# A state-space layer in a vision tower: order of GpSimd's work, the last two units, and unread products at W_out

## The edit

GpSimd adds the skip (and diagonal) behind six pairs instead of three. Units 30 and 31 are summed by VectorE into one, and TensorE adds that sum instead of the two. GpSimd's subtractions for the experts' weights wait until both gates of the Mamba block have been written (`y_out` is 2). Between the two sets' products at W_out, TensorE makes five products of 512 columns into a free bank, which nothing reads.

```diff
@@ TensorE, state_space
                     pooled(2 * j, (2,))
-                single(30)
                 pooled(28, (0, 1, 2))
-                single(31)
+                pe.wait_ge(S["prod"], UNITS + 1)
+                add(UNITS - 1)
                 for p in SETS:
+                    if p:
+                        keep_busy(5, len(ACC) + CT)
                     pe.wait_ge(S["y_out"], p + 1)
@@ VectorE, state_space
                 for i in range(21, UNITS):
                     weigh(i)
+                a, b = unit[(UNITS - 1) % NUB], unit[(UNITS - 2) % NUB]
+                dve.wait_ge(*did.latest())
+                tt(a, a, b, ALU.add).then_inc(*did("prod"))
                 gate(0)
                 finish(1)
                 gate(1)
@@ GpSimd
-                for j in POOLED[:3]:
+                for j in POOLED[:6]:
                     sum_pair(j)
                 for p in SETS:
                     pool.wait_ge(S["g0_used"], p + 1)
                     pool.wait_ge(S["res_silu"], 2 + DIT + MP * (p + 1))
                     y = channels(yb, p)
                     pool.tensor_tensor(y, y, channels(skip, p), ALU.add).then_inc(*did("du_done"))
-                for j in POOLED[3:]:
+                for j in POOLED[6:]:
                     sum_pair(j)
 
             def experts():
 
+                pool.wait_ge(S["y_out"], len(SETS))
                 for e in range(NE):
```

## The program it belongs to

```python
# _s6_forward, reduced to what the change touches
deltaA   = exp(delta * A)                     # decay, per channel and state n (16 states)
deltaB_u = (delta * u) * B
h_t = deltaA_t * h_{t-1} + deltaB_u_t;  y_t = sum_n h_t[n] * C_t[n]
y = y + u * D_param                           # the skip
y = y * silu(res)
out = y @ W_out
# then: h = layernorm(h + out); gate = h @ Wr; 8 experts, two per token
```

## Baseline

| | before |
|---|---|
| time, median of 3 (lowest to highest) | 600.71 us (598.76 to 601.65) |
| the profiled execution: its own time, its span | 597.8 us, 595.8 us |
| busy: TensorE, VectorE, ScalarE, GpSimd | 505.1, 385.5, 257.7, 138.1 us |
| mean granted clock of TensorE | 0.952 |
| granted clock 208 to 220, 220 to 228, 228 to 238, 238 to 245, 245 to 252 us | 1.00, 1.00, 0.83, 0.51, 1.00 |
| VectorE's weighing (128x1280), 32 of them | 1.48 us each |
| layer norm's scaling (VectorE, 128x320, both operands in SBUF), at 236.31 us, GpSimd idle | 0.49 us |
| experts' subtraction (VectorE, 128x320, both operands in SBUF), mean of 24, GpSimd splitting | 1.00 us |

### One profiled run, no edit

How to read it: one execution, slowest core, us unless ns; L and a number is a source line. 1 busy time by engine, 2 the same in 40 slices (tenths; PEclk the granted TensorE clock), 3 DMA queues, 4 the chain that set the end, 5 groups by cost and what they waited for, 6 DMA issues and landing times.

```text
span 595.8 us, 7484 instructions
## 1 busy us (share of the span) xinstructions
PE 505.1 (85%) x2834; PEld 392.7 (66%) x2834; DVE 385.5 (65%) x682; ACT 257.7 (43%) x455; POOL 138.1 (23%) x96
## 2 busy tenths in 40 slices
PE   2999998889878795899999054999986999999996
PEld 1566543765435453899998043887763787899995
DVE  1366779455877965677657967477548565765563
ACT  2352422137998541355633310153355544644431
POOL 0271000001595691077721001800000041000000
PEclk9999999899999998799999585999999999999999
DMA  9840000025000009800003000000097000000000
GB/s 291 284 171 0 2 1 0 1 99 219 1 0 1 1 12 417 360 2 1 2 1 142 0 0 1 1 2 1 1 378 338 1 2 0 1 1 1 1 1 22
DMA packets 5682, 41.08 MB, mean 69 GB/s; under 512 B 596, under 2 KB 1632, under 8 KB 4240
## 3 DMA queue, kind: packets, MB, share of 16 engines
q1 hardware_dynamic: 5648, 40.61, 17.5%
HBM read 40.28 MB, written 0.33 MB: 68 GB/s over the span
## 4 chain that ended last, share of the span: by engine, by line
PE 64%; DVE 22%; ACT 4%; issue 3%; POOL 3%; DMA 2%; SPq 1%; POOLq 0%; DVEq 0%; ACTq 0%
PE bank L526 20%; PE bank L555 8%; PE bank L557 8%; PE bank L556 8%; PE bank L817 5%; DVE SCR L1342 2%; DMA PAT<-in_patches 2%; PE bank L644 2%; PE bank L583 1%; PE bank L630 1%; DVE BIG L1342 1%; DVE PAT L1634 1%; PE bank L631 1%; PE bank L632 1%; DVE SCR L1620 1%
## 5 line engine op out<-in xcount | busy, mean ns | idle before, releaser
L2648 POOL TENSOR_TENSOR BIG_R<-BIG,WTOK_R 128x768 fp32r<-128x768 f32 x24 | 46.6, 1960 | 42.3 <-ACT WTOK_R L2247 42.3
L526 PE MATMUL bank<-H,PAT 128*128 128x160 f32 (+1 forms) x288 | 43.8, 313 | 2.2 <-issue 0.9
L526 PEld LDWEIGHTS bank<-H,PAT 128*128 128x128 f32 (+1 forms) x288 | 41.5, 197 | 4.9 <-issue 2.6
L555 PE MATMUL bank<-PAT_R,BIG_R 128*128 128x320 f32 x128 | 39.6, 309 | 0.0
L2147 ACT ACTIVATE SQ<-ZX 128x320 f32<-128x320 f32 x14 | 6.6, 469 | 60.3 <-DVE ZX L1380 60.0
L555 PE MATMUL bank<-WTOK_R,BIG_R 128*128 128x320 f32 x96 | 31.7, 330 | 0.4 <-DVE SCR L1692 0.4
L1620 DVE TENSOR_TENSOR SCR<-SCR,bank 128x1280 f32<-128x1280 f32 x18 | 26.0, 1484 | 8.0 <-PE bank L800 7.9
L526 PE MATMUL bank<-WTOK,BIG 128*128 128x512 f32 x72 | 31.1, 592 | 0.0
L556 PE MATMUL bank<-WTOK_R 128*128 128x320 f32 x96 | 30.7, 320 | 0.0
L557 PE MATMUL bank<-WTOK_R 128*128 128x320 f32 x96 | 30.6, 319 | 0.0
L2299 ACT ACTIVATE SCR<-PAT 128x640 f32<-128x640 f32 x36 | 26.8, 826 | 8.2 <-PE bank L817 8.2
(11 more groups left out here) (422 smaller groups left out, 1379.4 us busy)
## 6 DMA issues: line engine op xcount, KB each, us to landing
BIG<-in_w_exp SPq DMA_DIRECT2D x2, 4608.0 KB, 13.4
BIG<-in_w_fh SPq DMA_DIRECT2D x2, 4096.0 KB, 23.2
PAT<-in_patches SPq DMA_DIRECT2D x16, 256.0 KB
PAT<-in_w_l SPq DMA_DIRECT2D x1, 4096.0 KB, 15.9
WTOK<-in_w_tok SPq DMA_DIRECT2D x1, 2304.0 KB, 15.1
PAT<-in_w_l SPq DMA_DIRECT2D x1, 2192.0 KB, 7.8
WMAM<-in_w_mam SPq DMA_DIRECT2D x1, 2048.0 KB, 18.2
WTOK<-in_w_f SPq DMA_DIRECT2D x1, 2048.0 KB, 7.8
```

Source lines behind the costliest of these rows:

```text
L526: ins = pe.matmul(out, w[:, k, m0:m1], x[:, k] if xs is None else xs(k), start=(k == 0), stop=(k == tiles - 1))
L555: pe.matmul(out, wl, x, start=(first and k == 0), stop=False)
L2648: pool.tensor_tensor(BIG_R[:, c], BIG[:, c], exact(exp_hi[e % 2][:, at:at + PART]), ALU.subtract).then_inc(*did("w_lo"))
```

## On the chip

The kernel now needs 0.56% less time.

| | before | changed |
|---|---|---|
| time, median of 12 (lowest to highest) | 600.42 us (598.02 to 601.65) | 596.47 us (593.59 to 601.38) |
| ratio to before, 95% interval | | 0.9944 (0.9917 to 0.9971) |
| span of the profiled execution | 595.8 us | 594.3 us |
| mean granted clock of TensorE | 0.952 | 0.948 |

The kernel became faster by 0.56%, with an interval of 0.3 to 0.8%: 3.4 us by the ratio, 3.95 us by the medians.

What follows compares the result with a forecast made beforehand. VectorE's 32 weighing products set the Mamba stage's pace, unless TensorE waits for a pair GpSimd sums; TensorE's additions bound the second finish's start. Terms -4 - 1.8 - 2.6 - 0.2 + 2 = -6.6, so 594.1 us, range 590.0 to 598.7.

Steps and rivals of the forecast that it cites:

- skip additions: Mamba stage, pair of units 8 and 9: behind six pairs, VectorE's 4.33 us stall goes; -4.3 us, about 4 kept.
- last two units: Mamba stage's end: summing units 30 and 31 on VectorE takes one TensorE addition from before the second finish; -1.8 us.
- held splits: Second finish's four additions, 4.80 us under GpSimd's splits: -2.6 us; layer norm and splitting of x beside them: about +2.
- unread products: Before the second W_out products: 1.7 us gained by keeping the clock, 1.5 lost by running over; near -0.2 us.
- The clock at the experts' start: Experts' start: half clock, 0.51 over 238 to 245 us, left as it is, with no term in the sum.

## Afterwards

### Why the prediction came out right in direction, with too large a gain

The change measured 0.9944 of the time before, 3.4 us less; the prediction was 6.6 us less, at 594.1 us, with a range from 590.0 to 598.7 us that holds the measured 596.47.

**Main cause.** The time comes from the stretch in which the Mamba units are weighed and summed, by two parts. Moving GpSimd's skip additions behind six pairs lets the fourth pair be summed in time: unit 13 starts 1.70 us sooner where TensorE has full clock (25.26 us after the first weighing with the old order in the changed kernel, 23.56 with the new), and the kernel before with this part alone took 0.9969 of its time (0.9944 to 0.9994), 1.9 us. Summing the last two units on VectorE takes one addition off TensorE: the second finish starts 5.07 us after the last weighing instead of 6.60 with that part undone, 1.53 us. Together 3.2 us. The other two parts, the held splits and the unread products, change the way from the second finish to the experts only from 19.08 to 18.92 us. The 1.53 us rest on traces alone: with this part undone the kernel took 0.9934 of the time before, an interval (0.9908 to 0.996) that cannot show them.

These terms add up to 3.4 us, which is also the measured gain, but that they meet is partly luck. The two profiled executions lie 4.14 us apart up to the end of the experts: the kernel before has 1.43 us more of half clock in front of unit 13, and the changed kernel loses 0.68 us more at the experts' start. The interval of the measured gain runs from 1.7 to 5.0 us.

**The skip additions: right mechanism, wrong size.** The prediction took the 4.33 us that VectorE idled before unit 13 for the cost of the order and expected to keep 4. Between the two profiled executions it was 3.13 us (26.69 to 23.56). Three things were in the 4.33: 1.7 us of order; 1.4 us of half clock, at which TensorE ran the additions of the fourth pair (granted clock 0.87 and 0.78 there); and 1.2 us that stay with any order, since TensorE spreads unit 13's operand only after it has added the fourth pair, which GpSimd cannot finish sooner than 2.9 us after its units are weighed (1.17 to 1.19 us of idle time in all but one of the kernels with the new order, the exception having a half-clock spell ahead of it). Most of the 1.2 us were counted as won without a reason. Whether the half clock belongs to the order is not shown: it came within a microsecond of the end of TensorE's 2.72 us of waiting for the fourth pair, so the wait may have brought it, and the one other trace with the old order had its half clock earlier, from about 168 to 172 us, and waited only 1.16 us. This is the term that was mis-sized: 4 us forecast, 3.1 measured with the half clock and 1.7 without it. Where half clock falls before unit 9, the order is worth only 0.19 us (25.26 against 25.07 in the two such traces). Of the 3.2 us between the forecast of 6.6 and the 3.4 at full clock, 2.3 are this term, 0.3 the last two units and 0.6 the way from the second finish to the experts.

**The last two units.** Forecast 1.8 us, measured 1.53 in the traces: about right. GpSimd's last pair holds TensorE back by a third of a microsecond, so the two are level, as forecast.

**The held splits.** Forecast: 2.6 us won in the finish's additions, 2 lost in the norm and the split of x. Measured: 4.80 to 2.21 us, so 2.6 won; the two scalings from 1.14 us, first start to last end, to 3.54, so 2.4 lost. The sums are about right, but the second by luck in its parts. It was made from 1.00 us for a VectorE operation beside the splits, spread over the two scalings, the cast and the subtraction. But 1.00 us was a mean over 24 operations of which some met a split and some did not, as these two of the kernel before show:

```profile
250.94 0.48 DVE L1729 TENSOR_TENSOR SCR_R<-SCR,SCR_R 128x320 fp32r<-128x320 f32 x1
...
269.75 1.93 DVE L1729 TENSOR_TENSOR SCR_R<-SCR,SCR_R 128x320 fp32r<-128x320 f32 x1
```

GpSimd was idle at the first and splitting at the second. In the changed kernel only the two scalings met splits and lost all of the 2.4 us; the cast and the subtraction, behind the last split, kept 0.50 and 0.82 us. With the splits started early again in the changed kernel the scalings were back at 0.49 us each, and with four of the six held past the norm too, while the DMA queues wrote at a share of 0.96. Not foreseen was that the earlier finish would lie beside the splits for its whole length without the hold: then its additions take 7.04 us, and the way to the experts 21.32 us. So in the changed kernel the hold is worth 2.4 us, though against the kernel before it looks like nothing. The Trainium skill says in "SBUF — State Buffer", section "SBUF: two separate sides", that VectorE and GpSimd share a pair of ports as an exclusive lock, which a VectorE operation with two inputs in SBUF needs when GpSimd reads SBUF; the traces agree, as operations of 0.42 us take 1.93 to 2.04 beside GpSimd's splits, of which four took 7.85 us there, while those with one operand in PSUM keep their 0.49 or 1.80 us.

**The unread products.** Forecast as neutral: 1.7 us won by full clock, 1.5 lost by running over. The loss is there, 1.26 us. The gain is not: with the products removed, TensorE idled 2.90 us instead of the 5.54 of the kernel before, because the finish had become shorter, and its products ran at full clock anyway, 2.42 us, in the one trace of it. The experts then started 17.52 us after the second finish instead of 18.92. The comparison should have been made with the changed kernel without them, not with the kernel before. Without them the kernel took 0.9918 and 0.9924 of the time before in two runs; their intervals overlap that of the changed kernel, so the 1.4 us rest on the trace. Nor do the unread products always keep the clock: in the kernel with the splits not held, TensorE idled 3.48 us behind them, and the second set's products took 4.11 us.

**The clock at the experts' start,** left as it was in the prediction, came out 0.68 us worse: two spells of half clock in the first experts instead of one (18.29 to 18.97 us). Three kernels with one other part undone (the old order, the splits not held, no unread products) had 17.97 to 18.58 and one with two additions on TensorE 18.78, so no part of the change is shown to cause it.

**What stays open:** how often each place falls to half clock in the executions that are timed, since a profile shows one execution of a kernel; whether the longer wait of the old order brings the half clock behind it; and with both, whether the time gained is nearer to 3.4 us or to the 3.95 of the medians.

### What to carry to other kernels

A wait read from one profile is a sum: take out what the granted clock added and what the next constraint behind it will still ask for, and forecast only the rest. Before a mean is used as a price, look whether the operations in it all met what is priced. Price a filler against the kernel in which everything else has already been changed, as a gap that the other parts shorten may not cost the clock any more. Moving an engine's work out of one critical stretch puts it beside the next; here GpSimd's subtractions slowed the finish, the norm or the gate's ranking, wherever they lay.

### What the runs showed of the hardware that was not expected

The same code up to the second finish had its spells of half clock in different places. The granted clock of the kernel with two splits ahead of the norm, whose program is that of the changed kernel up to there, beside the changed kernel's (stretch, length, busy times by engine, granted clock, DMA):

```profile
168.00:173.00 5.00, 4.59 (x11) 2.68 (x12) 3.57 (x5) 5.00 (x8) 3.23 (x2) 0.66 0.00 0
...
198.00:203.00 5.00, 4.08 (x8) 2.36 (x8) 3.63 (x3) 2.20 (x4) 4.09 (x2) 0.50 0.00 0
```

```profile
168.00:173.00 5.00, 4.74 (x15) 2.51 (x15) 5.00 (x5) 5.00 (x8) 3.77 (x3) 1.00 0.00 0
...
198.00:203.00 5.00, 5.00 (x19) 3.01 (x18) 4.57 (x4) 4.66 (x7) 5.00 (x2) 1.00 0.00 0
```

The first needed 66.16 us from the first weighing to the second finish and the second 62.67: 3.5 us, as much as the whole change is worth. A spell at unit 24, around the first finish, stood in six of the eight traces of the table, with 1.1 to 2.0 us of added idle time each, but in neither that of the kernel before nor that of the changed kernel. The stretch adds up when the spells are taken apart: 62.67, plus 1.70 for the old order, plus 1.53 for the second addition, plus 1.43 for its own spell gives 67.33 for the kernel before. In the kernel with the splits not held, TensorE had been idle for 1.45 and 1.16 us ahead of that spell, and no longer.

The Trainium skill says in "TensorE: Matmul & The Clock Gate", section "What's actually happening", that the clock has only the two levels, 1.2 and 2.4 GHz, and that its monitor runs freely rather than from the kernel's start, so that the place of a change varies from run to run; the two traces of one code above agree.

GpSimd pays for the sharing too: its six splits took 10.87 us where few of VectorE's two-operand operations met them, 11.69 in the kernel before, and 13.42 where they met the first gate and the whole second finish.
